# A gradient stencil on TensorE in 64x64 tiles instead of 128x32 tiles, with one half of each step in exchanged partition halves

## The edit

The 128x32 tiles of the stencil become 64x64 tiles: 64 input partitions (two phases) by 64 output partitions (two phases). `same` are the two tiles in which a pair of phases feeds itself, `across` the two in which each pair feeds the other. `same` is left out for the neighbouring column group, where its weights are all zero. The order of the calls alternates between the two diagonal and the two off-diagonal tiles of the array. For the second half of a step the output is written into exchanged partition halves (`place = pair ^ half`), and GpSimd's addition of the squares puts it back in two operations of 64 partitions each. The gradient of a step is made in two stretches (`gradient_first`, `gradient_second`) that both work on both halves of the step; new semaphores order the tiles that add to one bank. `sq1` has two places now. The counts of `grad_done` and `sum_done` follow.

```diff
-        sq = [sb(f"sq{half}", [P, 2, HALF_COLS], at=gr) for half in range(2)]
+        sq = [sb("sq0", [P, 1, 2, HALF_COLS], at=gr), sb("sq1", [P, 2, 2, HALF_COLS], at=gr)]
...
+        a0_across, a1_same, b0_across, b1_same = sem("a0_across"), sem("a1_same"), sem("b0_across"), sem("b1_same")
...
-                def sums(s, half):
-                    pool.wait_ge(sq_done, 2 * s.number + half + 1)
-
+                def sums(s):
+
+                    pool.wait_ge(sq_done, 2 * s.number + 1)
                     need(pool, mag_done, s.number - 1)
-                    nc.gpsimd.tensor_tensor(ssum[:, s.two, half * HALF_COLS:(half + 1) * HALF_COLS],
-                                            sq[half][:, 0], sq[half][:, 1], ALU.add).then_inc(sum_done, 1)
+                    need(pool, sum_done, 3 * s.number)
+                    nc.gpsimd.tensor_tensor(ssum[:, s.two, 0:HALF_COLS], sq[0][:, 0, 0], sq[0][:, 0, 1], ALU.add
+                                            ).then_inc(sum_done, 1)
+
+                    pool.wait_ge(sq_done, 2 * s.number + 2)
+                    pool.wait_ge(sum_done, 3 * s.number + 1)
+                    for side in range(2):
+                        here, there = slice(side * SIDE, (side + 1) * SIDE), slice((1 - side) * SIDE, (2 - side) * SIDE)
+                        nc.gpsimd.tensor_tensor(ssum[here, s.two, HALF_COLS:2 * HALF_COLS],
+                                                sq[1][there, s.two, 0], sq[1][there, s.two, 1], ALU.add).then_inc(sum_done, 1)
 
...
-                def gradient(s, half):
-
-                    need(pe, sq_done, 2 * s.number + half - 1)
+                def stencil(s, half, d, part, near, across, first=False, last=False):
+
                     kinds = [(slice(k, k + 1), k) for k in range(HALF)] if s.top and half == 0 else [
                         (slice(0, HALF), 2 if s.strip else 1)]
-                    for part in (phi, plo):
-                        if half == 0:
-                            if part is phi:
-                                pe.wait_ge(hi_done, s.number + 1)
-                            else:
-                                pe.wait_ge(lo_done, s.number + 1)
-                        for near in range(2):
-                            for d in range(2):
-                                for e in range(PH):
-                                    cols = slice(e * ROWS, (e + 1) * ROWS)
-                                    u = 1 if not near else 2 if e >= PH // 2 else 0
-                                    for subs, v in kinds:
-                                        src = part[:, s.three, half * HALF + subs.start:half * HALF + subs.stop, :, u:u + UP]
-                                        last = T.matmul(
-                                            gps[half][cols, d, subs.start * GROUP * UP:subs.stop * GROUP * UP],
-                                            hmat[:, v, d, near, cols], src.rearrange("p b c u -> p (b c) u"),
-                                            start=part is phi and not near and subs.start == 0,
-                                            stop=part is plo and near == 1 and subs.stop == HALF)
-                    last.then_inc(grad_done, 1)
+                    for pair in range(2):
+                        side, place = pair ^ across, pair ^ half
+                        rows, into = slice(side * SIDE, (side + 1) * SIDE), slice(place * SIDE, (place + 1) * SIDE)
+                        u = 1 if not near else 2 * pair
+                        for subs, v in kinds:
+                            src = part[rows, s.three, half * HALF + subs.start:half * HALF + subs.stop, :, u:u + UP]
+                            ins = T.matmul(gps[half][into, d, subs.start * GROUP * UP:subs.stop * GROUP * UP],
+                                           hmat[rows, v, d, near, pair * SIDE:(pair + 1) * SIDE],
+                                           src.rearrange("p b c u -> p (b c) u"),
+                                           start=first and subs.start == 0, stop=last and subs.stop == HALF)
+                    return ins
+
+                def across(s, half, d, part, near, **flags):
+                    return stencil(s, half, d, part, near, 1, **flags)
+
+                def same(s, half, d, part, **flags):
+                    return stencil(s, half, d, part, 0, 0, **flags)
+
+                def gradient_first(s):
+
+                    need(pe, sq_done, 2 * s.number - 1)
+                    pe.wait_ge(hi_done, s.number + 1)
+                    across(s, 0, 0, phi, 0, first=True)
+                    same(s, 0, 1, phi, first=True)
+                    across(s, 0, 0, phi, 1)
+                    pe.wait_ge(lo_done, s.number + 1)
+                    same(s, 0, 1, plo).then_inc(a1_same, 1)
+                    across(s, 0, 0, plo, 0)
+                    need(pe, sq_done, 2 * s.number)
+                    across(s, 1, 0, phi, 0, first=True)
+                    across(s, 0, 0, plo, 1).then_inc(a0_across, 1)
+                    across(s, 1, 0, phi, 1)
+                    same(s, 1, 1, phi, first=True)
+                    across(s, 1, 0, plo, 0)
+                    same(s, 1, 1, plo).then_inc(b1_same, 1)
+                    across(s, 1, 0, plo, 1).then_inc(b0_across, 1)
+
+                def gradient_second(s):
+
+                    pe.wait_ge(a1_same, s.number + 1)
+                    across(s, 0, 1, phi, 0)
+                    pe.wait_ge(a0_across, s.number + 1)
+                    same(s, 0, 0, phi)
+                    across(s, 0, 1, phi, 1)
+                    same(s, 0, 0, plo, last=True).then_inc(grad_done, 1)
+                    across(s, 0, 1, plo, 0)
+                    pe.wait_ge(b1_same, s.number + 1)
+                    across(s, 1, 1, phi, 0)
+                    across(s, 0, 1, plo, 1, last=True).then_inc(grad_done, 1)
+                    across(s, 1, 1, phi, 1)
+                    pe.wait_ge(b0_across, s.number + 1)
+                    same(s, 1, 0, phi)
+                    across(s, 1, 1, plo, 0)
+                    same(s, 1, 0, plo, last=True).then_inc(grad_done, 1)
+                    across(s, 1, 1, plo, 1, last=True).then_inc(grad_done, 1)
 
...
                 for n in range(2 * LAG_GRAD, len(steps) + LAG_GRAD):
                     if n < len(steps):
                         y(steps[n])
-                    gradient(lagged(n, LAG_GRAD), 0)
+                    gradient_first(lagged(n, LAG_GRAD))
                     if n < len(steps) and ends_unit(steps[n]):
                         ghost_columns(steps[n])
-                    gradient(lagged(n, LAG_GRAD), 1)
+                    gradient_second(lagged(n, LAG_GRAD))
 
...
-                    need(act, grad_done, 2 * (s.number + 1 - PARTS))
+                    need(act, grad_done, 4 * (s.number + 1 - PARTS))
...
                 def squares(s, half):
-                    act.wait_ge(grad_done, 2 * s.number + half + 1)
-
-                    need(act, sum_done, 2 * s.number + half - 1)
-                    A.activation(sq[half][:], gps[half][:], ACT.Square).then_inc(sq_done, 1)
+                    act.wait_ge(grad_done, 4 * s.number + 2 * (half + 1))
+
+                    need(act, sum_done, 3 * s.number - (3 if half else 2))
+                    A.activation(sq[half][:, s.two * half], gps[half][:], ACT.Square).then_inc(sq_done, 1)
 
                 def last_magnitude(s, half):
-                    act.wait_ge(sum_done, 2 * s.number + 1 + half)
+                    act.wait_ge(sum_done, 3 * s.number + (3 if half else 1))
                     act.wait_ge(out_done, s.number - 1)
                     A.activation(mps[:, half], ssum[:, s.two, half * HALF_COLS:(half + 1) * HALF_COLS],
                                  ACT.Sqrt, bias=t["eps"][:], scale=1.0 / (4 * 9 * LIFT) ** 2).then_inc(mag_done, 1)
 
...
```

More of the change, by code:

```diff
@@ L931, in _ @@
                 for s in steps:
-                    for half in range(2):
-                        sums(s, half)
+                    sums(s)
             @block.tensor
@@ L1026, in _ @@
                 y(steps[1])
-                gradient(steps[0], 0)
+                gradient_first(steps[0])
                 y(steps[2])
                 ghost_columns(steps[1])
-                gradient(steps[0], 1)
+                gradient_second(steps[0])
                 y(steps[3])
                 ghost_columns(steps[2])
-                gradient(steps[1], 0)
+                gradient_first(steps[1])
                 y(steps[4])
                 ghost_columns(steps[3])
-                gradient(steps[1], 1)
+                gradient_second(steps[1])
                 y(steps[5])
-                gradient(steps[2], 0)
+                gradient_first(steps[2])
                 y(steps[6])
-                gradient(steps[2], 1)
+                gradient_second(steps[2])
                 y(steps[7])
-                gradient(steps[3], 0)
+                gradient_first(steps[3])
                 ghost_columns(steps[7])
```

(10 more changed lines are left out.)

## What the kernel has to compute

```python
# x: (8, 512, 512, 32) float32, W: (32, 32, 32, 32)
def _L0_conv_ref(x, W):                       # spectral convolution of 32x32 low modes
    xf = jnp.fft.rfft2(x, axes=(1, 2))
    low = xf[:, :32, :32, :]
    out_low = jnp.einsum('bxyc,xycd->bxyd', low, W.astype(xf.dtype))
    out_f = jnp.pad(out_low, ...)
    return jnp.fft.irfft2(out_f, s=(h, w), axes=(1, 2))

def _L1_conv_ref(x):                          # gradient magnitude of the pooled image
    pooled = _avg_pool3_same(x)
    grad_x = _depthwise3(pooled, kx)          # Sobel kernels / 4
    grad_y = _depthwise3(pooled, ky)
    return jnp.sqrt(grad_x * grad_x + grad_y * grad_y + 1e-6)

# _gn: normalisation over groups of two channels and the whole image
x = x + _L0_conv_ref(_gn(x), L0_conv_W)
x = x + _L1_conv_ref(_gn(x))
```

## The kernel as it stood

| | before |
|---|---|
| device time, median of 3 runs | 517.25 us (516.63 to 519.23) |
| span of the profiled execution, slowest core | 500.9 us (the eight cores 494.9 to 500.9) |
| PE (TensorE matmul) busy over the span | 450.8 us, 90% |
| DVE busy | 399.0 us, 80% |
| ACT busy | 335.7 us, 67% |
| POOL (GpSimd) busy | 209.3 us, 42% |
| chain that ended last, largest parts | PE gps 45%, PE yps 12% of the span |

### One profiled run, no edit

How to read it: one execution, slowest core, us unless ns; L and a number is a source line. 1 busy time by engine, 2 the same in 40 slices (tenths; PEclk the granted TensorE clock), 3 DMA queues, 4 the chain that set the end, 5 groups by cost and what they waited for, 6 DMA issues and landing times.

```text
span 500.9 us, 19255 instructions; the slowest of 8 cores (494.9 to 500.9 us)
## 1 busy us (share of the span) xinstructions
PE 450.8 (90%) x8506; PEld 271.1 (54%) x8506; DVE 399.0 (80%) x514; ACT 335.7 (67%) x374; POOL 209.3 (42%) x189
## 2 busy tenths in 40 slices
PE   0687799897897989999999999999999999999982
PEld 0122233346775655556796566765557755555531
DVE  1676897893787869888888888988888788889665
ACT  1000121313483578988889898898888889899795
POOL 2300000000261545565556655556555655556464
PEclk9977899997978999999999999999999999999997
DMA  8999999995957676777776777777787668843234
GB/s 245 344 319 344 341 343 332 340 349 183 277 171 176 186 218 170 235 245 230 231 214 208 247 204 243 224 237 229 190 268 225 206 192 259 244 136 110 82 112 158
DMA packets 29283, 116.03 MB, mean 232 GB/s; under 512 B 6240, under 2 KB 8560, under 8 KB 26768
## 3 DMA queue, kind: packets, MB, share of 16 engines
q1 hardware_dynamic: 28816, 114.13, 73.0%
q0 software_dynamic: 384, 0.67, 0.5%
HBM read 78.47 MB, written 34.21 MB: 225 GB/s over the span
## 4 chain that ended last, share of the span: by engine, by line
PE 60%; DVE 5%; issue 3%; ACT 2%; POOL 1%; POOLq 0%; DVEq 0%; ACTq 0%
PE gps L1006 45%; PE yps L984 12%; DVE xb L1127 2%; DVE gt L1163 1%; POOL ssum L925 1%; DVE plo L1147 1%; ACT phi L1068 1%; PE yps L958 1%; ACT mps L1089 1%; PE gps L943 1%; DVE xb L1157 1%; PE yps L943 0%; ACT sq L1077 0%; PE mps L984 0%; DVE xb L1136 0%
## 5 line engine op out<-in xcount | busy, mean ns | idle before, releaser
L925 POOL TENSOR_TENSOR ssum<-sq 128x512 f32<-128x512 f32 x146 | 188.9, 1296 | 155.5 <-ACT sq L1077 148.4
L1077 ACT ACTIVATE sq<-gps 128x1024 f32<-128x1024 f32 x146 | 148.1, 1019 | 37.4 <-PE gps L1006 37.0
L1006 PE MATMUL gps<-phi,hmat 128*32 128x512 f16 (+1 forms) x2592 | 155.9, 362 | 3.0 <-ACT sq L1077 2.5
L1006 PE MATMUL gps<-plo,hmat 128*32 128x512 f16 (+1 forms) x2592 | 156.0, 360 | 0.8 <-issue 0.8
L1127 DVE SCALAR_TENSOR_TENSOR xb<-yps,y_unscale,xb 128x1024 f32<-128x1024 f32 (+1 forms) x78 | 90.8, 1173 | 36.3 <-PE yps L984 36.2
L1006 PEld LDWEIGHTS gps<-plo,hmat 128*32 128x32 f16 x2592 | 74.4, 97 | 56.5 <-issue 2.0
L1147 DVE SCALAR_TENSOR_TENSOR plo<-xb,lift,phi 128x1040 f16<-128x1040 f32 (+1 forms) x80 | 99.5, 1252 | 6.0 <-ACT phi L1068 5.9
L467 DVE BATCH_NORM_STATS2 bn<-xb 128x6 f32<-128x512 f32 x120 | 72.6, 678 | 31.9 <-DMA xb<-x_rows 31.9
L1006 PEld LDWEIGHTS gps<-phi,hmat 128*32 128x32 f16 x2592 | 71.7, 97 | 43.6 <-ACT sq L1077 4.5
L1157 DVE SCALAR_TENSOR_TENSOR xb<-xb,mean,mps 128x1024 f32<-128x1024 f32 (+1 forms) x78 | 90.9, 1173 | 1.2 <-ACT mps L1089 1.2
L1068 ACT ACTIVATE phi<-xb,lift 128x1040 f16<-128x1040 f32 (+1 forms) x80 | 84.6, 1068 | 9.3 <-DVE xb L1136 9.3
(11 more groups left out here) (151 smaller groups left out, 196.2 us busy)
## 6 DMA issues: line engine op xcount, KB each, us to landing
xb<-x_tiles SPq DMA_DIRECT2D x72, 520.0 KB, 5.5
out_units<-xb SPq DMA_DIRECT2D x288, 113.8 KB
xb<-x_rows SPq DMA_DIRECT2D x15, 2048.0 KB, 19.7
wt_t<-w_dram SPq DMA_DIRECT2D x2, 2048.0 KB, 27.2
xb<-x_rows SPq DMA_DIRECT2D x2, 1024.0 KB, 17.6
gt<-gt SPq DMA_DIRECT2D x8, 128.0 KB, 2.4
gt<-gh SPq DMA_DIRECT2D x8, 128.0 KB, 2.4
xb<-x_strip SPq DMA_DIRECT2D x1, 520.0 KB, 6.0
```

The source lines that it names most:

```text
L925: nc.gpsimd.tensor_tensor(ssum[:, s.two, half * HALF_COLS:(half + 1) * HALF_COLS], sq[half][:, 0], sq[half][:, 1], ALU.add).then_inc(sum_d ...
L1006: last = T.matmul(gps[half][cols, d, subs.start * GROUP * UP:subs.stop * GROUP * UP], hmat[:, v, d, near, cols], src.rearrange("p b c u -> ...
L1077: A.activation(sq[half][:], gps[half][:], ACT.Square).then_inc(sq_done, 1)
```

## On the chip

The kernel now needs 7.0% more time.

The changed kernel takes 551.82 us (four runs, 551.50 to 552.11) against 516.94 us before (four runs, 515.47 to 519.23). The ratio is 1.070 with a 95% interval of 1.062 to 1.078: slower by 7%.

The account below looks back on a forecast made before the run. TensorE was taken to bound the gradient pass; without the zero tiles all four engines come close, at 4.2 us a step instead of 4.48. 0.28 us over 73 steps is 20 us: 517 - 20 = 497 us, range 484 to 518.

Parts of the forecast that it names:

- TensorE bounds the kernel before, and 48 matmuls instead of 64 at the same pace of 53 ns save 0.84 us a step: Gradient pass: TensorE is the limit; stencil falls from 3.38 to 2.54 us of a 4.48 us step, TensorE needing about 3.65.
- An addition over 64 partitions costs as much as one over 128: GpSimd's additions of squares in the gradient pass: 1.29 us each, so three take 3.86 us a step.
- GpSimd needs three additions and some waits, 4.1 us a step: GpSimd in the gradient pass: 3.86 us for three additions, estimated 4.1 with waits on its own results.
- ACT 4.0, DVE 3.9 us: all four engines close, a step of 4.2 us, 497 us: Gradient pass after the change: step falls 0.28 us over 73 steps, 20 us off 517; perfect hiding would give 482 us.
- The strongest way to slower: 64x64 tiles miss the pace, 548 us: TensorE's stencil: wider loads and shared-bank writes make matmuls 80 ns, a step about 4.9 us; chance of slower 0.22.

## Looking back

### Why the prediction was wrong

The main cause: GpSimd's third addition, the one that puts the exchanged halves back, made GpSimd the bound of the gradient pass, at 5.0 us a step against 4.48 us before. With the second half added in one operation, everything else of the change kept (which leaves the exchanged halves where they are), the kernel took 501.4 us, a ratio of 0.966; the kernel before with GpSimd's three additions alone took 555.2 us, a ratio of 1.068, close to the 1.070 of the whole change.

Point by point:

- *TensorE bounds the kernel before, and 48 matmuls instead of 64 at the same pace of 53 ns save 0.84 us a step.* The bound and the pace were right. In the changed kernel's timeline 38 stencil matmuls of one step were loaded between 308.63 and 310.52 us, 50 ns each, with four 64x64 tiles at work. How much TensorE alone saves no run shows, since another engine set the step in each: GpSimd in the changed kernel, and with one addition for the second half, where the step fell to 4.31 us, DVE (busy for 39.59 of 40 us, TensorE for 38.35).
- *An addition over 64 partitions costs as much as one over 128.* Right: 1.28 us for `64x512` and for `128x512`.
- *GpSimd needs three additions and some waits, 4.1 us a step.* This is the step that failed. It treated GpSimd as an engine that runs by itself, and put at nothing what DVE's work costs it. It measured 5.0 us, because the additions and low_x, the DVE operation that makes the float16 rest plo out of two tensors in SBUF, exclude each other: of two that overlap in time, the one that was issued second stands still until the first is done. low_x holds GpSimd up by (1660 - 1280) + 2 x (1483 - 1280) = 786 ns a step (means of its additions against the 1280 ns of an undisturbed one). With 3.84 us of additions and 0.37 us of pauses this is the 5.0 us. When low_x was given one input (which leaves out the subtraction of phi) and so held for 0.57 us instead of 1.10, the hold-up fell to 337 ns, the step to 4.59 us and the time to 521.7 us. No run removed the exclusion altogether.
- *ACT 4.0, DVE 3.9 us: all four engines close, a step of 4.2 us, 497 us.* The 4.2 us rested on GpSimd's 4.1 and missed with it. With the third addition gone the step was 4.31 us and the time 501 us, near the forecast, but by another sum: with two additions instead of the three that were counted, and with DVE as the bound, whose 3.9 us left out the time that low_x stands behind an addition (1713 ns each instead of 1364).
- *The strongest way to slower: 64x64 tiles miss the pace, 548 us.* The time came out close to that number by luck, for another reason. The tiles kept the pace, and neither the wider weight loads nor two row halves writing one PSUM bank held it up.

The sign of the exclusion was in the trace of the kernel before. There GpSimd (POOL in the rows) and low_x only touch, and the timeline shows it as about 0.1 us of low_x's duration or less (1.34 us here, against 1.28 where low_x comes first in the changed kernel):

```profile
302.58 1.26 DVE L1157 SCALAR_TENSOR_TENSOR xb<-xb,mean,mps 128x1024 f32<-128x1024 f32 x1
302.81 1.28 POOL L925 TENSOR_TENSOR ssum<-sq 128x512 f32<-128x512 f32 x1 [1.71 <-ACT sq L1077]
...
304.36 1.28 DVE L1127 SCALAR_TENSOR_TENSOR xb<-yps,y_unscale,xb 128x1024 f32<-128x1024 f32 x1 [0.52 <-PE yps L984]
304.51 1.29 POOL L925 TENSOR_TENSOR ssum<-sq 128x512 f32<-128x512 f32 x1 [0.42 <-ACT sq L1077]
...
305.56 1.34 DVE L1147 SCALAR_TENSOR_TENSOR plo<-xb,lift,phi 128x1040 f16<-128x1040 f32 x1
```

The second addition ends at 305.80, and low_x (L1147) at 306.90, 1.10 us later, as in the changed kernel. The two other big operations of DVE, L1127 and L1157, which have one operand in SBUF and one in PSUM, show nothing of the kind: between 200 and 480 us they take 1.26 to 1.29 us, with an addition beside all but one of them, and the additions beside them take their usual 1.28 us. With this read, the sum for GpSimd would have been up to 3 x 1.28 + 1.10 = 4.94 us even without pauses, above the 4.48 us of a step.

The rule behind it is in the Trainium skill (SBUF — State Buffer, Who interferes with whom): a DVE instruction with two SBUF inputs contends with a GpSimd instruction that reads SBUF, the contention over the shared ports is an exclusive lock, and the order of issue decides who blocks. The trace agrees, with 2.09 us instead of 1.28 for an addition issued behind low_x and 2.18 instead of 1.28 us for low_x behind an addition. The same section says that `tensor_scalar` can enter a two-port mode and then contends as well; the one-input low_x, which held DVE for 0.57 us and still stretched additions, agrees with that too.

### What to carry to other kernels

Idle time of an engine is not free room: 121.3 us in 62.5 steps, 1.9 us a step, of slack on GpSimd looked like enough for a 1.3 us addition, but GpSimd and certain DVE instructions can only take turns, so add up the time of both before giving GpSimd more. Look for the pair in the trace: a DVE instruction that ends a constant time after an addition does, or an addition that is long just when a DVE instruction ran first. And a rearrangement that must be undone costs by the instruction: splitting one operation over 128 partitions into two over 64 doubled its time, and that ate what leaving out 25% of the stencil's matmuls could have gained. A kernel that has that gain and the halves in their places was not run.

### What the runs showed of the hardware beyond that

- Four 64x64 tiles, two for each row half, kept the pace of four 128x32 tiles: 50 to 53 ns for a matmul of 512 columns, with both tiles of a call (`across` or `same`) writing the two partition halves of one PSUM bank. The Trainium skill (TensorEngine Tiling (Array Packing), Restrictions and Gotchas) says that different row tiles cannot access the same PSUM bank simultaneously; in different partition halves of the bank this trace shows no such cost, and the measurement decides.
- `tensor_scalar` from float32 to float16 over 1040 elements held DVE for 0.57 us, about half of the 1.10 us of the two-input form (both counted from the end of the addition that it stood behind), also when its operands were written as five pieces.
- In the unchanged forward pass the granted clock differs between cores and executions of one kernel: mean 0.92 over the span on most cores of most runs, 0.97 on others. In one execution of the changed kernel the cores at 0.97 took 535.6 and 539.6 us and the six at 0.91 to 0.93 took 545.8 to 549.9 us.
